# One decoder layer on one core: four moves in the order of the work in the state-space and attention turns

**Trace summary.** The page is one execution under the profiler, slowest core; times in us unless marked ns, Lnnn a source line. Parts: engine busy times, 40 slices in busy tenths (PEclk is TensorE's granted clock), DMA queues, the critical chain, the costliest instruction groups (busy, mean ns, idle before and its releaser), DMA issues.

```text
span 1384.0 us, 24707 instructions
## 1 busy us (share of the span) xinstructions
PE 1016.3 (73%) x5712; PEld 615.6 (44%) x5713; DVE 917.1 (66%) x1589; ACT 635.3 (46%) x1131; POOL 685.2 (50%) x561
## 2 busy tenths in 40 slices
PE   2584978887887888788788878745530399999970
PEld 1231545544553454355445535524420266666640
DVE  4996876787678777767876786776767343434336
ACT  3565555554655555455546545534448322222210
POOL 0003877886787788678777877600018311111110
PEclk9687899999999999999999999977655699999995
DMA  9903767766676677577667756354243323232319
GB/s 339 332 17 97 223 197 223 226 189 201 220 226 182 203 231 213 176 224 224 195 201 229 220 175 212 111 208 164 106 141 153 122 76 91 76 91 76 91 56 361
DMA packets 139640, 245.56 MB, mean 177 GB/s; under 512 B 15536, under 2 KB 40624, under 8 KB 139616
## 3 DMA queue, kind: packets, MB, share of 16 engines
q1 hardware_dynamic: 131632, 222.46, 51.3%
q0 software_dynamic: 5680, 18.65, 3.6%
q10 hardware_dynamic: 2304, 4.20, 0.8%
HBM read 203.49 MB, written 41.75 MB: 177 GB/s over the span
## 4 chain that ended last, share of the span: by engine, by line
PE 48%; DVE 21%; issue 17%; ACT 6%; DMA 3%; DVEq 1%; SPq 1%; ACTq 1%; POOL 1%; POOLq 0%
PE bank L1013 9%; PE bank L1056 8%; PE bank L1231 5%; DVE h L1387 5%; PE bank L1213 5%; PE bank L1214 5%; DVE mx L1406 5%; PE bank L1041 2%; PE bank L1044 2%; PE bank L995 2%; DMA o_r<-pair_y 1%; DVE f_cv L1320 1%; PE bank L1201 1%; PE bank L1028 1%; ACT vf L788 1%
## 5 line engine op out<-in xcount | busy, mean ns | idle before, releaser
L568 POOL TENSOR_TENSOR hC<-h,Cs 128x512 f32<-128x512 f32 x256 | 333.7, 1312 | 156.2 <-DVE h L1387 151.4
L1387 DVE TENSOR_TENSOR_SCAN h<-bank,dBu 128x512 f32<-128x512 f32 x256 | 307.8, 1212 | 39.4 <-POOL dBu L561 39.4
L1013 PE MATMUL bank<-hC,identF 128*128 128x512 f32 x512 | 285.9, 640 | 32.3 <-ACT uy L749 32.3
L761 ACT ACTIVATE bank<-delta,negA 128x512 f32 (+1 forms) x256 | 176.5, 689 | 266.0 <-DVE h L1387 262.1
L1056 PEld LDWEIGHTS bank<-vf,pT 128*128 128x128 f32 x1280 | 169.1, 191 | 8.9 <-issue 7.6
L805 ACT ACTIVATE pT<-bank,cqk 128x512 f32<-128x512 f32 (+3 forms) x256 | 133.0, 526 | 85.3 <-PE bank L1044 80.4
L561 POOL TENSOR_TENSOR dBu<-du,Bs 128x512 f32<-128x512 f32 x128 | 162.2, 1267 | 19.0 <-DMA Bs<-bc_rows 10.7
L1056 PE MATMUL bank<-vf,pT 128*128 128x33 f32 x1280 | 166.3, 264 | 0.0
L621 POOL DMA_INDIRECT pair_y<-e_y,ids x39 | 37.4, 959 | 222.3 <-DVE e_y L1621 216.6
L1369 DVE TENSOR_TENSOR dBu<-bank,Bs 128x512 f32<-128x512 f32 x128 | 86.6, 676 | 91.7 <-ACT bank L809 87.8
L1406 DVE TENSOR_REDUCE mx<-bank 128x1 f32<-128x128 f32 (+3 forms) x256 | 113.1, 483 | 48.5 <-PE bank L1030 48.3
(11 more groups left out here) (226 smaller groups left out, 1749.9 us busy)
## 6 DMA issues: line engine op xcount, KB each, us to landing
Bs<-bc_rows SPq DMA_DIRECT2D x256, 256.0 KB, 3.9
Cs<-bc_rows SPq DMA_DIRECT2D x256, 256.0 KB, 3.8
slots_x<-zeros SPq DMA_DIRECT2D x1, 10023.0 KB, 37.6
e_x<-slots_x SPq DMA_DIRECT2D x39, 257.0 KB, 3.2
q_st<-q_parts SPq DMA_DIRECT2D x64, 128.0 KB, 3.6
k_st<-k_parts SPq DMA_DIRECT2D x64, 128.0 KB, 3.9
o_r<-pair_y SPq DMA_DIRECT2D x16, 512.0 KB, 9.9
wg<-in_wg_t SPq DMA_DIRECT2D x8, 704.0 KB, 10.0
```

Of the source, the lines that this page charges most:

```text
L568: nc.gpsimd.tensor_tensor(hC[:, n % NHC], h[:, n % NH], Cs[n % NCC][:], ALU.mult).then_inc(hC_done, 1)
L761: nc.scalar.activation(ps_dA[(n + 2) % NDA][:], delta[:, nx % 2], ACT.Exp, scale=negA[:, nx % NG, (n + 2) % NST:(n + 2) % NST + 1]).then_i ...
L1013: mm(ps_y[:], identF[:], hC[:, n % NHC], start=n == 0, stop=n == NST - 1, skip_group_check=True).then_inc(y_acc, 1)
L1387: v.tensor_tensor_scan(h[:, n % NH], ps_dA[n % NDA][:], dBu[:, n % NDB], 0.0, ALU.mult, ALU.add).then_inc(scan_done, 1)
```

**Old kernel.**

| | before |
|---|---|
| median of 3 runs | 1388.79 us |
| profiled execution, its own time | 1385.98 us |
| its span in the trace | 1384.0 us |
| TensorE busy | 1016.3 us (73%) |
| VectorE busy | 917.1 us (66%) |
| GpSimd busy | 685.2 us (50%) |
| ScalarE busy | 635.3 us (46%) |
| VectorE's dBu (L1369), idle before it | 91.7 us, of which 87.8 until ScalarE's copy of du (L809) |
| chain that ended last: TensorE, VectorE, issue, ScalarE | 48%, 21%, 17%, 6% |
| mean granted TensorE clock | 0.889 of full speed |

**Reference program.**

```python
x = x + attn(layernorm(x))                  # BitLinear q, k, v, o; 16 heads of 32, causal softmax
x = x + ssm(ctx_1024, z=layernorm(x))       # below
x = x + moe(layernorm(x))                   # 8 experts, top 2

# ssm, for 512 channels e, 16 states n, 512 steps t
u     = silu(conv(in_proj(ctx)) + conv_b)
delta = softplus(dt_proj_w @ dt_lo + dt_proj_b)
dA    = exp(delta * A[e, n])
state = state * dA + (delta * u) * B[n, t]
y     = sum_n(state * C[n, t]) + D * u
y     = y * silu(z)

# attn, for each head
p = softmax(where(causal, q @ k.T / sqrt(32), -1e30));  o = p @ v
```

**Change tried.** The copy of the next turn's du to PSUM stood at the end of ScalarE's turn and now stands in its step 14. In each of TensorE's steps, the value products left from the turn before (step 0) and the products for the maxima now stand ahead of the accumulation of hC. ScalarE's softplus pieces stand two in step 2 and two in step 3 (one each in steps 2 to 5 before), behind the copy of y instead of ahead of it; GpSimd's five pieces stand in steps 4, 4, 5, 6, 6 (5 to 9 before). GpSimd forms its dBu two steps ahead of the scan, not one.

```diff
--- before.py
+++ after.py
@@ -73,7 +73,8 @@
 POOL_DBU = [n for n in range(NST) if n not in DVE_DBU]
 NDV, NPL = len(DVE_DBU), len(POOL_DBU)
 LAG = 3
-DELTA_STEP = [5, 6, 7, 8, 9]
+DELTA_STEP = [4, 4, 5, 6, 6]
+SOFT_STEP = {2: [0, 1], 3: [2, 3]}
 MT_STEP = 7
 
 NDA, NDB, NBB, NCC, NH, NHC, NPT = 2, 4, 4, 4, 4, 4, 3
@@ -569,15 +570,16 @@
 
             def turn(it, c, last):
                 for n in range(NST):
-                    if n + 1 in POOL_DBU:
-                        drive(it, n + 1, c)
-                    if n == NST - 1 and not last:
+                    if (n + 2) % NST in POOL_DBU and n + 2 < NST:
+                        drive(it, n + 2, c)
+                    if n == NST - 2 and not last:
                         pool.wait_ge(du_done, it + 2)
                         drive(it + 1, 0, 1 - c)
                     if n >= 1:
                         times_C(it, n - 1)
-                    if n in DELTA_STEP:
-                        softplus_end((it + 1) % TURNS, 1 - c, it + 2, DELTA_STEP.index(n))
+                    for part in range(5):
+                        if DELTA_STEP[part] == n:
+                            softplus_end((it + 1) % TURNS, 1 - c, it + 2, part)
                 times_C(it, NST - 1)
 
             pool.wait_ge(du_done, 1)
@@ -766,10 +768,15 @@
                         apart(act, act_steps)
                         nc.scalar.activation(pT[:, 2], uy[:, it], ACT.Identity,
                                              scale=par[:, g, DC + 2:DC + 3]).then_inc(Du_done, 1)
-                    if DT_STEP < n < DT_STEP + 5:
-                        softplus_mid((it + 1) % NG, it + 2, (it + 1) % 2, n - DT_STEP - 1)
                     if n == LAG - 1 and not first:
                         y_home(it - 1)
+                    for part in SOFT_STEP.get(n, []):
+                        softplus_mid((it + 1) % NG, it + 2, (it + 1) % 2, part)
+                    if n == NST - 2:
+                        act.wait_ge(du_done, it + 2)
+                        act.wait_ge(dBu_dve, it * NDV + 2 * NDV)
+                        apart(act, act_steps)
+                        nc.scalar.activation(ps_du[:], du[:, (it + 1) % 2], ACT.Copy).then_inc(dup_done, 1)
                     if n == Q_STEP + 1:
                         act.wait_ge(q_ev, it + 2)
                         act.wait_ge(d_parts, it * 32 + 32)
@@ -803,10 +810,6 @@
                         act.wait_ge(st_ps, it * 16 + i + 1)
                         act.wait_ge(pv_done, it * 16 + (i + 1 if i else NPT))
                         nc.scalar.activation(pT[:, i % NPT, 0:w], ps_sc[i % 2][:, 0:w], ACT.Exp, scale=cqk[:, 0:1]).then_inc(exp_done, 1)
-                act.wait_ge(du_done, it + 2)
-                act.wait_ge(dBu_dve, it * NDV + 2 * NDV)
-                apart(act, act_steps)
-                nc.scalar.activation(ps_du[:], du[:, (it + 1) % 2], ACT.Copy).then_inc(dup_done, 1)
 
             turn(0, True)
             with act.Fori(0, TURNS - 1) as i:
@@ -1061,18 +1064,18 @@
                 b, g = it // NG, it % NG
                 for n in range(NST):
 
+                    if n == 0 and not first:
+                        for i in range(16 - VALUE_LAG, 16):
+                            values(it - 1, i)
+                    for m in MAX_STEP[n]:
+                        scores(it, m)
                     if n >= LAG:
                         accumulate(it, n - LAG)
                     elif not first:
                         accumulate(it - 1, NST + n - LAG)
-                    if n == 0 and not first:
-                        for i in range(16 - VALUE_LAG, 16):
-                            values(it - 1, i)
                     if n == LAG + 1:
                         pe.wait_ge(Du_done, it + 1)
                         mm(ps_y[:], identF[:], pT[:, 2], start=False, stop=False, skip_group_check=True)
-                    for m in MAX_STEP[n]:
-                        scores(it, m)
                     if n == DT_STEP:
 
                         pe.wait_ge(o_ev, it * HG + 1)
```

**Effect.** Change in run time: -3.4%.

The change took the kernel from 1389.61 us (median of 4 runs, 1388.18 to 1391.33) to 1343.04 us (median of 4 runs, 1340.74 to 1343.92). The ratio is 0.966, with a 95% interval of 0.964 to 0.968: 46.6 us less. The profiled execution after has a span of 1341.9 us.

A forecast was written before the change was run, and what follows sets the result against it. VectorE was taken to bound each turn's first half and TensorE the second; 4.9 - 1.1 - 1.2 = 2.6 us in each of 15 turn ends, 39 us, gave 1350 us, with 8 chances in 10 for 1331 to 1374.

The forecast's parts named there:

- VectorE limits the first half and TensorE the second: Each turn: VectorE busy 23.14 of 26.80 us in the first half, TensorE 20.49 of 21.00 in the second, which stays.
- At most 4.9 us a turn: At each turn's end: upper bound on the gain, from 1.9 us of early scan work and 3.0 us of waits.
- 1.9 from the scan that leaves the first half: VectorE's first dBu (0.69) and first scan (1.21) run inside its 5.86 us idle time before the du copy.
- 3.0 from the maxima's waits for scores: VectorE waits 3.0 us a turn for scores; with scores first on TensorE, most of it goes.
- Less 1.10 us for the accumulation that now stands ahead of the transposed maxima: On TensorE, one accumulation more between the last scores and the transposed maxima costs 1.10 us a turn.
- less 1.2 us, estimated, for maxima that wait for scores: Maxima now wait for scores as the two still hand two banks to and fro: about 1.2 us a turn.
- GpSimd nearly fills the first half, but hC has three steps of slack: Three more GpSimd operations of 1.28 us make 21.7 us in some 24 of the first half; hC has slack.
- The second half loses its waits for GpSimd, without use: In the second half the waits for GpSimd go, with no gain, as TensorE sets that half.
- TensorE waits 2.2 us a turn for the copy of y: TensorE waits 2.2 us a turn for the copy of y, with the next scores queued behind it.
- The way to the other side, 1404 us: TensorE, waiting on maxima, holds back y; crowded GpSimd brings hC late: about 1 us lost a turn; slower 0.08.

**Why the prediction was right, and where a step of it failed.**

The prediction was 1350 us, from 1331 to 1374; measured were 1343.0 us. The direction, the size and the place of the gain held, but its terms were off in both directions, and that they nearly cancelled is in part luck.

The main cause is that two of the four parts act together: the copy of du in ScalarE's step 14 and the scores ahead of the accumulation on TensorE. With these two moves alone the kernel took 1328.6 us against 1390.0, 61 us less. The copy alone gave 11 us, the order alone 23, so 27 us exist only when both are made. Below, a turn is cut in two: the first half goes from TensorE's first product for the maxima to mT, ScalarE's write of the transposed maxima, and the second from there to the next turn's first product, as means of 15 turns of a profiled execution.

About half of the 27 us can be read at the turn's end. With only the copy moved, VectorE did its first scan early and then stood idle for 3.87 us until the first scores, which TensorE formed behind an accumulation of 1.10 us. With only the order changed, the scores were there 1 us sooner, but VectorE was at its first dBu, behind 5.87 us of waiting for the copy. Whichever came later set the first maximum: from mT to it took 22.78 us before, 22.33 and 22.66 with one part each, and 21.34 with both, so 0.87 us a turn, 13 us, are there only with both.

Much of the rest goes with TensorE's granted clock. In the kernel before, it fell in every turn for some 3.4 us to half (from 2.4 to 1.2 GHz) among the products for the maxima, and four products of a projection took 1.91 us there in place of 1.03. With the copy alone this happened in 11 of 15 turns, whose first halves took 1.5 us more than those of the other four; with the order alone in 13; with both in none, where it fell at the last of these products or behind them, or not at all. From these turns, some 18 of the 61 us are the clock's, by estimate, and some 9 of the 27. Why the fall moved stays open, and no run held the clock fixed. The mean clock over the whole execution hides it: 0.889 before, 0.890 with the two moves.

- *VectorE limits the first half and TensorE the second, so the gain must come in the first and the second stays.* It held in the main: with the two moves the first half went from 25.67 to 22.51 us. The second went from 22.01 to 21.02, since the accumulation that stood ahead of the first product now stands behind it. The second half stayed with TensorE, 19.92 us busy of 20.30 in a turn of the full change.
- *At most 4.9 us a turn: 1.9 from the scan that leaves the first half, 3.0 from the maxima's waits for scores.* The two moves gave 47.68 - 43.53 = 4.15 us a turn, below the bound, but not in the way that was added up: the two depend on each other, and some 1.2 of the 4.15 are the clock's, for which the prediction had no term. That leaves some 2.9 us, an estimate, for what it did count.
- *Less 1.10 us for the accumulation that now stands ahead of the transposed maxima, less 1.2 us, estimated, for maxima that wait for scores.* Both were too large. From the start of the last small operation on the maxima to mT it took 3.15 us on average before and 3.25 us with the two moves, so the accumulation cost 0.1 us, not 1.10: mT is written behind ScalarE's dA, which waits for the next scan, and that was already late. And with the scores first, VectorE's longest wait for them inside the first half was about 0.2 us in the turn that was read. As some 2.9 us remained where the sum had 2.6, the 4.9 was too large as well.
- *GpSimd nearly fills the first half, but hC has three steps of slack, so its extra operations are free.* This step failed. GpSimd's load came as forecast (21.58 us of 23.40, forecast 21.7), but it is not free: with the two moves and the moved softplus the kernel took 1342.8 us, 14 us more than without the softplus, and with only GpSimd's five softplus pieces put back to steps 5 to 9 in the full change it took 1330.6 us, 12 us less. Slack was counted for hC alone. With the two moves and the moved softplus, VectorE's subtraction with both inputs in SBUF waited each turn until GpSimd's operation was done, 1.64 us in place of 0.69. TensorE formed its last scores 0.94 us later, then ran at half clock, and ScalarE waited 1.0 us for the transposed maxima: the first half grew by 0.91 us. In the full change, GpSimd and VectorE waited 95.6 and 94.3 us for rows of B, against 45.9 and 41.9 with the pieces put back; how its 12 us divide stays open.
- *The second half loses its waits for GpSimd, without use.* This held: GpSimd's dBu two steps ahead, on top of the two moves, took 1328.4 us against 1328.6.
- *TensorE waits 2.2 us a turn for the copy of y, with the next scores queued behind it; with the scores first this no longer holds them back.* The runs agree, and it explains why the softplus part, which moves the copy of y ahead, helps only without the new order: with scores in their old place, softplus and GpSimd's lead brought the kernel from 1378.9 to 1356.1 us; with scores first, they cost 14.5. The copy of y was not moved by itself.
- *The way to the other side, 1404 us: a TensorE held by the maxima and a crowded GpSimd.* The crowding was there, at 12 to 14 us for the whole kernel, not enough to turn the sign.

So 1343 came out as about 61 us won and 14 given back, where the prediction had 39 won and nothing given back. It landed near because a gain from the clock and a cost of a crowded GpSimd, neither of which it had counted, stood on opposite sides.

**What to carry to other kernels.**

Where two engines meet at one point, first scan on one and first scores on the other, moving either alone buys little; look at what comes second there, and price the moves together. Look at the granted clock turn by turn and not only as a mean: here the same mean hid falls to half clock at places of different cost, and turns of one kernel with and without such a fall gave its price. When a change moves several things off different waits, run the parts without each other: here a quarter of the gain was given back by a part that was useful only before another part was made. And an engine with slack in its own chain may still be in the way of others: check what else runs while its new work does, here VectorE's instructions with both inputs in SBUF beside GpSimd, and the loads whose buffers it frees.

**What the hardware showed that was not expected.**

- VectorE's subtraction of 128x512 elements with both inputs in SBUF took 0.69 us with the two moves alone, where GpSimd was in a gap, and 1.63 to 1.64 us in all 15 turns when GpSimd's 1.27 us operations ran back to back, while the scan with an input in PSUM stayed at 1.21 us. VectorE got its turn between two of these operations; GpSimd's next one then took 1.71 us.
- A small operation can suffer more than a large one: the subtraction on the maxima, 128x16 elements, took 0.17 us in a gap of GpSimd and 1.19 us beside a GpSimd operation.
- In the full change the large subtraction took 0.67 us at its median and 1.67 us at most. When it comes first, GpSimd's operation is the longer one: with GpSimd's five softplus pieces moved alone, an operation that began 0.21 us behind the subtraction took 1.60 us.
- TensorE's clock fell to half (1.2 GHz) for 3.4 us about once a turn in the kernel before. With the copy of du moved alone, the price was 1.5 us where it fell among the products for the maxima, and about 0.4 us where it fell behind them with the two moves alone.
- A row of B took 3.1 us at least, 4.2 us at the median and 7.9 us at most from issue to landing in the full change; with the two moves alone it was 3.0, 3.9 and 6.6 us. The second half of the turn shown after has the DMA engines busy at a share of 0.87.
